# Four edits to a fused two-layer block: no zero-state products in opening tiles, clamped exponentials on GpSimd, probabilities in the scores' buffer, rank 102 from two sorted lists

### What is the reference?

```python
# first layer, feed-forward: N = 1024, k = 102
z = x_flat @ ternary_quant(W_syn).T + b_syn
k = max(1, int(N * (1.0 - TARGET_SPARSITY)))
topv, _ = jax.lax.top_k(z, k)
thresh = topv[:, -1:]
hidden = jnp.where(z >= thresh, jax.nn.relu(z), 0.0)
out = hidden @ ternary_quant(W_out).T + b_out

# second layer, attention: 16 heads, DK = DV = 128, M = 64, CLAMP = 32
s = hs @ Ws1.T @ Ws2.T + bs2
s = jnp.clip(s, -CLAMP, CLAMP).reshape(B, T, H, M).transpose(0, 2, 1, 3)
z = jax.lax.cumlogsumexp(s, axis=2)
es = jnp.exp(s)
enz = jnp.exp(-z)
A = jnp.where(mask, jnp.einsum('bhtd,bhjd->bhtj', q, k) * scale, 0.0)
ok = enz * jnp.einsum('bhtj,bhjm->bhtm', A, es)
qv = jax.nn.softmax(ok, axis=-1)
W2 = jnp.where(mask, jnp.einsum('bhtm,bhjm->bhtj', qv * enz, es), 0.0)
o = jnp.einsum('bhtj,bhjd->bhtd', W2, v)
```

### What does the change do?

1. The loop over tiles 1 to 13 becomes tile 0, a loop over 1 to 7, tile 8 written out, a loop over 9 to 13. In tiles 0 and 8, which open a sequence, TensorE leaves out the products with `csum`, `s_qk` and, for the groups whose `s_v` is still zero, `s_v`; VectorE writes the first state by a copy in place of a sum. The memsets of the states and the branches around them in the loop go, but for one memset of a quarter of `s_v`.
2. ScalarE takes exp straight from PSUM, without the clip on VectorE; GpSimd then bounds the result to exp(-32) and exp(32). TensorE waits for GpSimd in place of ScalarE.
3. The probabilities `pr` are written over the scores `ox`; `xT` moves into the arena.
4. The 1024 values are split into elementwise maxima and minima of the two halves, 512 each. Thirteen rounds on the maxima and seven on the minima (25 and 13 passes of 512 in place of 25 passes of 1024) give two sorted lists, from which a min and a max of 51 and 52 elements give the 102nd. The passes are also placed earlier in the steps, so that the threshold is formed earlier in group 1.

```diff
...
@@ -50,14 +51,20 @@
 MISC = 16
 Y_STEPS = 2
 N_SOFT = 3
-N_TOP = 2 * ROUNDS
+PAIR_ROUNDS = (TOPK // 2 + 7) // 8
+TOP_ORDER = []
+for _m in range(2 * ROUNDS - 1):
+    TOP_ORDER += [(_list, _m) for _list, _rounds in enumerate((ROUNDS, PAIR_ROUNDS)) if _m < 2 * _rounds - 1]
+TOP_SKIP = (TOPK - 1 - TOPK // 2) // 8 - 1
+TOP_PASSES = len(TOP_ORDER)
+N_TOP = TOP_PASSES + 3
 LUT_PARTS = ((0, KD * INTER), (KD * INTER, KD * INTER), (2 * KD * INTER, KI * D))
 
 F_PARTS = ((P, 0, 0, 3 * P, 0), (P, 1, 0, 2 * P, 3), (LAST, 1, 2 * P, P, KI - 1))
 V_F = 2 * len(F_PARTS)
 
-TOP_OF = {2: (0, 7), 3: (7, 15), 0: (15, 23), 1: (23, N_TOP - 1)}
-TOP_FIRST = 8
+TOP_OF = {2: (0, 13), 3: (13, 26), 0: (26, TOP_PASSES), 1: (TOP_PASSES, TOP_PASSES)}
+TOP_FIRST = 12
 TOP0_AT = 27
 Z_BANKS = (4, 7)
...
         x_part = sb("x_part", [P, 2, D], F16)
-        top8 = sb("top8", [P, 2, 8])
+        tops = [sb("top_greater", [P, 8 * (ROUNDS - TOP_SKIP)]), sb("top_lesser", [P, 8 * PAIR_ROUNDS])]
...
@@ -181,13 +187,14 @@
         qk = cut(1024)
         qkT = cut(1024)
...
         am = cut(512)
         wm = cut(512)
         ox = cut(256)
-        pr = cut(256)
+        pr = ox
         pT = cut(256)
         o_gated = cut(512)
         o_sb = cut(512)
...
+            for first in range(0, TILES, SEQ_TILES):
                 for g in range(GROUPS):
-                    step(i, g)
+                    step(first, g)
+                with eng.Fori(first + 1, min(first + SEQ_TILES, TILES - 2)) as i:
+                    for g in range(GROUPS):
+                        step(i, g)
             for i in (TILES - 2, TILES - 1):
                 for g in range(GROUPS):
                     step(i, g)
             step(TILES, 0)
             step(TILES, 1)
+
+        def opens(i):
+
+            return isinstance(i, int) and i < TILES and i % SEQ_TILES == 0
 
         def has_before(i):
             return not isinstance(i, int) or i > 0
@@ -661,6 +673,7 @@
             def step(i, g):
                 now, nxt, prv, prv2, tile1, tile2 = parts(i, g)
                 n1, p1, p2 = (g + 1) % GROUPS, (g - 1) % GROUPS, (g - 2) % GROUPS
+                state = not (opens(i) and g > 0)
                 if now:
 
                     unit(pe, g_rope, i, g, 2, 2)
@@ -668,13 +681,13 @@
                         ins = pe.transpose(bank[:, h // GH, (h % GH) * P:(h % GH + 1) * P], qk[:, h * P:(h + 1) * P], ident[:])
                     ins.then_inc(p_qkT, 1)
 
-                    unit(pe, c_es, i, g)
-                    if g == 0:
-                        reached(pe, reset_qk, i, 2, 2)
+                    unit(pe, g_es, i, g)
                     if g == 2 and tile1:
                         reached(pe, z_v, i + 1, VZ, 1)
-                    mm(bank[:, 3, 0:256], tri[:], es[:, g % 2, :], True, False)
-                    mm(bank[:, 3, 0:256], last_row[:], csum[:, g * 256:(g + 1) * 256], False, True).then_inc(p_cs, 1)
+                    ins = mm(bank[:, 3, 0:256], tri[:], es[:, g % 2, :], True, opens(i))
+                    if not opens(i):
+                        ins = mm(bank[:, 3, 0:256], last_row[:], csum[:, g * 256:(g + 1) * 256], False, True)
+                    ins.then_inc(p_cs, 1)
                 if prv:
 
                     unit(pe, g_pr, i, g - 1, 2, 2)
@@ -722,14 +735,14 @@
                         unit(pe, c_esT, i, g)
                     for h in range(GH):
                         lo, q = (h % 2) * M, h // 2
-                        mm(bank[:, 6 - h % 2, q * P:(q + 1) * P], esT[lo:lo + M, p1 % 2, q * P:(q + 1) * P], pT[lo:lo + M, q * P:(q + 1) * P], True, True)
+                        ins = mm(bank[:, 6 - h % 2, q * P:(q + 1) * P], esT[lo:lo + M, p1 % 2, q * P:(q + 1) * P], pT[lo:lo + M, q * P:(q + 1) * P], True, True)
 
                     unit(pe, v_s2, i, g - 1 - GROUPS)
-                    if g == 1:
-                        reached(pe, reset_v, i, 1, 1)
+                    if opens(i) and g == GROUPS - 1:
+                        pe.wait_ge(reset_v, 1 + i // SEQ_TILES)
                     if now:
                         unit(pe, v_sg, i, g)
-                    for h in range(GH):
+                    for h in range(GH if state else 0):
                         lo, q = (h % 2) * M, h // 2
                         ins = mm(bank[:, 6 + h % 2, 256 + q * P:256 + (q + 1) * P], pT[lo:lo + M, q * P:(q + 1) * P], s_v[lo:lo + M, 2 * p1 + q, :], q == 0, False)
                     ins.then_inc(p_w2, 1)
@@ -740,8 +753,9 @@
                     unit(pe, v_su, i, g - GROUPS)
                     for h in range(GH):
                         s = (GH * g + h) * M
-                        mm(bank[:, 4, h * M:(h + 1) * M], am[:, h * P:(h + 1) * P], es[:, g % 2, h * M:(h + 1) * M], True, False)
-                        ins = mm(bank[:, 4, h * M:(h + 1) * M], qkT[:, h * P:(h + 1) * P], s_qk[:, s:s + M], False, True)
+                        ins = mm(bank[:, 4, h * M:(h + 1) * M], am[:, h * P:(h + 1) * P], es[:, g % 2, h * M:(h + 1) * M], True, opens(i))
+                        if not opens(i):
+                            ins = mm(bank[:, 4, h * M:(h + 1) * M], qkT[:, h * P:(h + 1) * P], s_qk[:, s:s + M], False, True)
                     ins.then_inc(p_ok, 1)
 
                     for h in range(GH):
@@ -786,7 +800,7 @@
                     unit(pe, v_w2, i, g - 1)
                     for h in range(GH):
                         q, w = h // 2, slot(h) * P
-                        ins = mm(bank[:, 6 + h % 2, 256 + q * P:256 + (q + 1) * P], wm[:, w:w + P], v_sb[:, p1 % 2, h * P:(h + 1) * P], False, q == 1)
+                        ins = mm(bank[:, 6 + h % 2, 256 + q * P:256 + (q + 1) * P], wm[:, w:w + P], v_sb[:, p1 % 2, h * P:(h + 1) * P], not state and q == 0, q == 1)
                     ins.then_inc(p_o, 1)
                 if prv:
...
@@ -843,7 +857,7 @@
                         unit(pe, v_sg, i, g + 1)
                         l0_z(i + 2, 1)
                     if tile1:
-                        unit(pe, v_sc, i, g + 1)
+                        unit(pe, c_es, i, g + 1)
                         l0_out(i + 1)
 
...
@@ -1103,11 +1117,12 @@
                     copy(o_sb, bank[:, 6:8, 256:512]).then_inc(c_o, 1)
                 if nxt:
 
+                    unit(act, p_s, i, g + 1)
+                    unit(act, p_s2, i, g - 1)
+                    act.activation(es[:, (g + 1) % 2, :], bank[:, 3, 0:256], ACT.Exp, scale=exp_scale).then_inc(c_es, 1)
                     unit(act, p_v, i, g + 1)
                     unit(act, p_s2, i, g - 1)
                     act.activation(v_sb[:, (g + 1) % 2, :], bank[:, 4, :], ACT.Copy, scale=unscale).then_inc(c_v, 1)
-                    unit(act, v_sc, i, g + 1)
-                    act.activation(es[:, (g + 1) % 2, :], es[:, (g + 1) % 2, :], ACT.Exp, scale=exp_scale).then_inc(c_es, 1)
                     unit(act, p_g, i, g + 1)
...
@@ -1138,29 +1153,42 @@
                     reached(dve, z_mm, j, 2, c + 1)
                     stt(z[:, c * 512:(c + 1) * 512], bank[:, Z_BANKS[c], :], z_scale, b_syn[:, c * 512:(c + 1) * 512], ALU.mult, ALU.add).then_inc(z_sb, 1)
 
+            def l0_pairs(j):
+
+                reached(dve, z_hT, j, 1, 0)
+                reached(dve, z_sb, j, 2, 2)
+                for n, op in enumerate((ALU.max, ALU.min)):
+                    apart(dve)
+                    tt(zw[:, n * 512:(n + 1) * 512], z[:, 0:512], z[:, 512:1024], op).then_inc(z_pair, 1)
+
             def l0_top(j, steps):
 
                 for n in steps:
-                    r, strike = n // 2, n % 2
-                    if n == 0:
-                        reached(dve, z_sb, j, 2, 2)
+                    which, m = TOP_ORDER[n]
+                    half = zw[:, which * 512:(which + 1) * 512]
+                    r = max(0, m // 2 - TOP_SKIP) if which == 0 else m // 2
+                    top = tops[which][:, 8 * r:8 * r + 8]
+                    if m == 0:
+                        reached(dve, z_pair, j, 2, which + 1)
+                        reached(dve, z_top, j, N_TOP, 0)
                     else:
-                        reached(dve, z_top, j, N_TOP, n)
-                    src = z if r == 0 else zw
-                    if strike:
-                        if n == 1:
-                            reached(dve, z_hT, j, 1, 0)
-                        apart(dve)
-                        dve.match_replace(out=zw, in_to_replace=top8[:, r % 2, :], in_values=src, imm_value=LOW).then_inc(z_top, 1)
+                        reached(dve, z_top, j, N_TOP, TOP_ORDER.index((which, m - 1)) + 1)
+                    apart(dve)
+                    if m % 2:
+                        dve.match_replace(out=half, in_to_replace=top, in_values=half, imm_value=LOW).then_inc(z_top, 1)
                     else:
-                        apart(dve)
-                        dve.max(out=top8[:, r % 2, :], in_=src).then_inc(z_top, 1)
+                        dve.max(out=top, in_=half).then_inc(z_top, 1)
 
             def l0_hidden(j):
 
```

(120 more changed lines are left out.)

### Where does the old version spend its time?

One profiled execution on the slowest core, in us unless ns is written; L12 is line 12 of the kernel. 1 busy time (PEld: TensorE's weight loads), 2 busy tenths in 40 slices (PEclk: granted clock), 3 DMA queues, 4 the chain that ended last, 5 costly groups with the idle time before them and its releaser, 6 DMA issues.

```text
span 1411.0 us, 30385 instructions
## 1 busy us (share of the span) xinstructions
PE 1320.6 (94%) x10380; PEld 981.0 (70%) x10380; DVE 1242.5 (88%) x1907; ACT 651.7 (46%) x1916; POOL 721.9 (51%) x840
## 2 busy tenths in 40 slices
PE   4777579999999999999999999999999999999996
PEld 2332257777787877777777778787777777777875
DVE  7898998989898999999898989899999989897552
ACT  4356534444444444444444444454444444444453
POOL 4003645464545546555556454564655555645464
PEclk9899899999999999999999999999999999999998
DMA  9260000000000000000000000000000000000000
GB/s 304 93 213 1 8 1 9 2 13 1 5 6 4 7 4 7 4 7 0 11 0 11 0 4 7 4 7 4 7 1 10 0 11 0 7 1 5 2 5 4
DMA packets 20915, 27.87 MB, mean 20 GB/s; under 512 B 2854, under 2 KB 18906, under 8 KB 19852
## 3 DMA queue, kind: packets, MB, share of 16 engines
q1 hardware_dynamic: 20876, 27.36, 5.7%
HBM read 23.16 MB, written 4.19 MB: 19 GB/s over the span
## 4 chain that ended last, share of the span: by engine, by line
DVE 47%; PE 27%; issue 20%; ACT 3%; DVEq 2%; POOL 1%; DMA 1%; POOLq 0%; SPq 0%; ACTq 0%
PE bank L514 23%; DVE zbuf L1154 10%; DVE top L1157 9%; DVE arena L1448 4%; DVE arena L1490 3%; DVE arena L1504 2%; DVE arena L1447 1%; DVE arena L1560 1%; PE bank L668 1%; ACT arena L1096 1%; DVE arena L1537 1%; DVE arena L1485 1%; DVEq L80 1%; DVE s_qk L1534 1%; PE bank L537 1%
## 5 line engine op out<-in xcount | busy, mean ns | idle before, releaser
L867 ACT ACTIVATE arena<-bank 128x512 f32<-128x512 f32 (+3 forms) x400 | 230.5, 610 | 400.9 <-PE bank L781 323.2
L514 PE MATMUL bank<-arena 128*128 128x128 f32 (+3 forms) x3072 | 391.0, 283 | 3.0 <-DVE arena L1485 1.1
L514 PE MATMUL bank<-w_f,x_f 128*128 128x512 f16 x1536 | 357.8, 381 | 7.5 <-POOL w_f L1657 2.4
L514 PEld LDWEIGHTS bank<-arena 128*128 128x128 f32 (+2 forms) x3072 | 327.7, 181 | 35.4 <-ACT arena L867 5.5
L514 PEld LDWEIGHTS bank<-w_f,x_f 128*128 128x128 f16 x1536 | 147.1, 99 | 170.1 <-ACT arena L867 10.8
L1157 DVE MAX8 top<-zbuf 128x8 f32<-128x1024 f32 x208 | 254.0, 1221 | 9.6 <-DVE zbuf L1154 2.3
L1154 DVE MATCH_REPLACE8 zbuf<-top,zbuf 128x1024 f32<-128x1024 f32 x192 | 232.2, 1209 | 0.2
L1720 POOL TENSOR_TENSOR arena<-arena 128x512 f32<-128x512 f32 x64 | 81.8, 1277 | 255.9 <-DVE arena L1448 254.4
L1490 DVE RECIPROCAL arena<-csum 128x256 f32<-128x256 f32 x64 | 111.4, 1740 | 0.0
L1096 ACT ACTIVATE arena<-arena,small 128x64 f32<-128x64 f32 x256 | 85.5, 337 | 47.2 <-DVE small L1539 47.2
L514 PE MATMUL bank<-s_qk,arena 128*128 128x64 f32 x512 | 99.0, 275 | 0.0
(11 more groups left out here) (244 smaller groups left out, 2378.2 us busy)
## 6 DMA issues: line engine op xcount, KB each, us to landing
wo<-in_u SPq DMA_DIRECT2D x4, 512.0 KB, 5.9
x_in<-in_u SPq DMA_DIRECT2D x16, 128.0 KB, 2.0
w_f<-in_wqT SPq DMA_DIRECT2D x2, 1024.0 KB, 6.0
w_f<-in_wvT SPq DMA_DIRECT2D x2, 1024.0 KB, 10.0
arena<-in_wkT SPq DMA_DIRECT2D x2, 1024.0 KB, 4.8
xy_scratch<-wo SPq DMA_DIRECT2D x4, 512.0 KB, 10.7
wo<-in_woT SPq DMA_DIRECT2D x1, 2048.0 KB, 8.2
xy_in<-xy_scratch SPq DMA_DIRECT2D x16, 128.0 KB, 2.0
```

Of the source, the lines that this page charges most:

```text
L514: return pe.matmul(o, lhsT, rhs, start=start, stop=stop)
L867: return act.activation(o, i_, ACT.Copy, scale=scale)
```

### What were the times without the change?

| quantity | value |
|---|---|
| time, median of 3 runs | 1411.83 us (1410.36 to 1414.12) |
| profiled execution | 1412.81 us, its span 1411.0 us |
| busy in the span | PE 1320.6 us (94%), PEld 981.0 (70%), DVE 1242.5 (88%), ACT 651.7 (46%), POOL 721.9 (51%) |
| mean granted TensorE clock | 0.987 of full speed |
| 950 to 1027 us | PE busy 76.75 of 77 us, DVE 72.02, ACT 35.65, POOL 42.53 |
| 180 to 257 us | PE busy 70.43 of 77 us, DVE 71.64 |
| first start of the feed-forward step L1511 (VectorE, once a tile, in g = 0) | 187.1 us in tile 0, 1332.9 us in tile 15 |
| chain that ended last | DVE 47%, PE 27%, issue 20%, ACT 3%, POOL 1% |

### What happened to the run time?

The edit cost 4.6% of the run time.

The changed kernel takes 1478.19 us (median of 4 runs, 1476.22 to 1481.49) against 1412.97 us of the kernel before on the same chip. The ratio is 1.0465, with a 95% interval of 1.0447 to 1.0484. The forecast was 1391 us, with a range of 1376 to 1402.

A forecast was written before the change was run, and what follows sets the result against it. The prediction took VectorE as the first limit and TensorE's fixed order of work as a second just below it. Savings of 10 us (steady tiles), 9 (tiles 0 and 8) and 2 (setup) made 21, hence 1391 us, range 1376 to 1402.

The forecast's parts named there:

- VectorE's relief: Work VectorE sheds in each tile: roughly 4.5 us, of which about 0.8 shows in 13 tiles, 10 us in all.
- The short passes: VectorE's passes over 512 values: 0.69 and 0.68 us each, 38 taking about 26 us in place of 30.4.
- the pairing and the merging: VectorE's added work for the two halves of the values: gives back 2 us of what the passes save.
- TensorE's order: TensorE's fixed order of work in a tile: a second limit just below VectorE's, estimated at 75 to 75.5 us.
- sums by tile: VectorE's savings and additions counted over a whole tile: roughly 4.5 us less a tile.
- GpSimd's bound: Between exp and the cumulative sum: 0.6 us in all 64 groups would add 38 us, 1429 us; slower had chance 0.04.
- The opening tiles: Tiles 0 and 8: TensorE sheds 7 us a tile of products; with VectorE relieved, 9 us together shows.
- The setup: Before the first tile, whose passes lie on VectorE's path: 2 us gained.

### Why was the prediction wrong?

It said 1391 us, range 1376 to 1402; the kernel took 1478 us, above the range and in the other direction. A steady tile below is one in the middle of a sequence, and its time the distance from one tile's reciprocal of the denominators to the next tile's. The mask is VectorE's operation that masks the scores of a group, which TensorE then reads.

**The cause.** VectorE got too much to do ahead of the mask of group 3. The passes that find rank 102 were laid out anew, 13, 13, 12 and none in groups 2, 3, 0 and 1, and the pairing of the halves, two operations and 2.37 us, was put into group 2 as well. From the mask of group 2 to the mask of group 3 VectorE is busy 19.6 us in place of 16.8. The pairing is the larger part of that; the passes there went from 7.4 to 8.6 us. Group 1 has no pass at all. In the kernel before, the mask was over only 0.57 us ahead of TensorE's need. Now TensorE idles 1.62 us for it in each steady tile, and in nine of them its granted clock then falls from 2.4 to 1.2 GHz for about 6.8 us. Those tiles take 82.2 us in place of 76.1. Two runs show it from both sides. The changed kernel with only the distribution of the passes altered (9, 13, 12, 4) took 1428.4 us. The kernel before, with two of its passes moved from group 1 to group 2 and nothing else changed, took 1477.0 us, as long as the changed kernel. With VectorE's order eased in the changed kernel (passes 9, 14, 13, 2, the pairing behind the softmax work of group 2, the threshold later in group 1) it took 1414.2 us, so almost all of the loss lay in that order.

**VectorE's relief: smaller than forecast, and worth nothing.** The short passes were put at 0.69 and 0.68 us and measured 0.689 and 0.675. The relief was put at 4.5 us a tile and measured 3.1 in a steady tile (71.1 us busy before, 68.0 after). The forecast let the pairing and the merging take back 2 us. The pairing took 2.4, the merging 0.5, and the comparison with the threshold grew from 1.3 to 1.8 us. The prediction let 0.8 us a tile of the relief through to the time, 10 us in all. None came. In a steady tile of the kernel before, TensorE has no wait above 0.13 us and is busy 75.85 of 76.1 us, and in thirteen tiles its waits sum to 2.4 us. At most 0.25 us a tile could be gained by taking its waits away. That VectorE was busy 71 of 76 us and led the chain of waits did not make it the limit. Whether TensorE's order has its floor at 75 to 75.5 us, as was estimated, stays open: with the bound left out and VectorE's order eased, TensorE was busy 75.4 of the 76.7 us of a tile.

**The step that failed: sums by tile.** The prediction added up VectorE's work over a whole tile and found it lighter. TensorE waits by group. Group 2 became heavier while group 1 became empty, and an engine that works in order can't borrow from the next group. The diff showed the 13 and the 0 in one line, and the pairing's place in another; where in the tile the work falls was never priced. The Trainium skill, "PSUM — Partial Sum Buffer", section "Engine vs sequencer instructions", states that the queues of ScalarE, VectorE and GpSimdE are strict FIFO; the timeline agrees, the mask standing behind group 2's last passes although its input was there for over 4 us.

**The clock was left out of the sum.** The prediction treated a wait as costing its length. With superfluous products issued where TensorE waits, the kernel took 1449.7 us in place of 1478.2, so about 28 us were the price of the lower clock and not of the wait. By "TensorE: Matmul & The Clock Gate" of the Trainium skill, section "Part 1: The HAM clock gate (the "warmup" mystery)", TensorE runs at 1.2 or 2.4 GHz depending on how busy it has been; the windows agree, 0.66 over the 10 us after the wait and 1.00 when the wait was filled.

**GpSimd's bound: named as the strongest way to slower, wrongly called hidden.** The prediction priced it at 0.61 us and a handover in all 64 groups, for 1429 us, and thought that TensorE's projections and transposes hide it. The operation takes 1.07 us. With the bound left out the changed kernel took 1441.6 us, 37 us less. At the same clock a tile became 1.2 to 1.6 us shorter, the wait at the mask going from 1.62 to at most 1.18 us, and the clock was low for less time. This share overlaps with that of the passes: with VectorE's order eased, the same removal gained only 7 us (1414.2 to 1407.2).

**The opening tiles: right in direction, too large.** 9 us were forecast for the products left out in tiles 0 and 8. With VectorE's order eased, tile 0 took 73.0 in place of 76.1 us and tile 8 75.2 in place of 77.2, 5 us together, and not by TensorE's products alone, since VectorE's work in these tiles changed too. In the changed kernel itself the waits and the lower clock ate it: 76.2 and 78.1 us. The 7 us a tile of TensorE's work that was forecast to go does not show in full. With VectorE's order eased, TensorE's time outside its waits fell by 5.5 us in tile 0, where it also ran 3.4 us at the lower clock, and by 5.1 us in tile 8. Its waits grew from 5.4 to 7.8 us and from 1.1 to 4.2 us; the longest, 2.8 us, was for GpSimd.

**The setup.** 2 us were forecast; the first denominators come 1.8 us earlier (183.6 against 185.4 us). With VectorE's order eased they come 4.7 us earlier (180.7 us).

**What remains.** The whole change with its order eased took 1414.2 us against 1412.5, so its gains in the setup and the opening tiles (about 10 us) only pay for its steady tiles, 77.1 against 76.1 us. Without the bound a steady tile takes 76.7 us. Of the rest the trace shows a wait of 1.10 us for the probabilities, which VectorE's reciprocal of the sums holds up behind the pairing. Whether another order would make the change a gain was not tried, and the probabilities written over the scores were not run apart.

### What carries over to other kernels?

When work of a background engine is spread over the steps of a pipeline, sum it step by step up to the next operation that the limiting engine waits for, not over the whole period; a change that lightens the total can still overfill one step. Read from the trace how far ahead of its reader each such operation ends (here 0.57 us), and compare that with what is added ahead of it. Look first whether the limiting engine waits at all: if it doesn't, relief elsewhere has no wait to take away. A wait of TensorE can cost more than its length, here 1.62 us and about 3 us by the clock in nine tiles, so price both.

### What did the runs show of the hardware?

- An idle TensorE stretch of 1.62 us was followed by about 6.8 us at 1.2 GHz in nine steady tiles, by about half of that in tile 7, and by none in tiles 6 and 13, all with the same wait. In the changed kernel without the bound, a wait of 1.16 to 1.18 us went with tile times of 77.7, 79.3 and 81.0 us. The loss is not a fixed price of a wait.
- The pairing (a VectorE operation of 512 elements with both inputs in SBUF) takes 0.68 us where GpSimd runs no product of 512 beside it, and up to 1.76 us where it does. In the changed kernel the pair takes 2.37 us, and GpSimd's product of 512 goes from 1.27 to 1.72 us in the same stretch:

```profile
633.07 2.37 DVE L1162 TENSOR_TENSOR zbuf<-zbuf 128x512 f32<-128x512 f32 x2
...
634.85 1.72 POOL L1723 TENSOR_TENSOR arena<-arena 128x512 f32<-128x512 f32 x1
```

  Behind the softmax chain, where GpSimd works on the normalisation, the pair took 2.89 us, in the runs with VectorE's order eased. The Trainium skill, "GPSIMD Engine Reference", section "1. Specifications", lists GpSimd's SBUF interface as shared with VectorE, with contention where a VectorE instruction has two SBUF inputs; these rows agree.
- GpSimd's two-step bound of 128x256 in place took 1.07 us, where its product of the same size took 0.61 us (L1739) and VectorE's clip from PSUM had taken 0.54 us.
